# Counting stage of a graph network: one-hot masks of eight steps built by one two-operand bf16 comparison, steps interleaved in pairs

## What was changed

Eight steps' masks come from one `tensor_tensor` per mask instead of eight `tensor_scalar`. Its first operand is the ramp, now stored with each number twice and repeated over the four pairs of a lot; its second is the eight values, repeated over the 128 columns. The masks are stored so that the two steps of a pair alternate element by element, and TensorE reads every second element. The values are held in bf16 instead of fp32.

```diff
-    iob = sb("ciob", [P, P], BF16)
-    dhot, shot = sb("dhot", [P, RING, P], BF16), sb("shot", [P, RING, P], BF16)
+    PAIRS = LOT // 2
+    iob = sb("ciob", [P, P, 2], BF16)
+    dhot, shot = sb("dhot", [P, RING // 2, P, 2], BF16), sb("shot", [P, RING // 2, P, 2], BF16)
...
-        dve.tensor_copy(iob[:], k.iota)
+        dve.tensor_copy(iob[:], k.iota.unsqueeze(2).broadcast_to([P, P, 2]))
         dve.drain().then_inc(blank, 1)
+
+        def lot_of(values, lot):
+            return (values[:, lot * LOT:(lot + 1) * LOT].rearrange("p (a b) -> p a b", b=2).unsqueeze(2)
+                    .broadcast_to([P, PAIRS, P, 2]))
+        count = iob[:].unsqueeze(1).broadcast_to([P, PAIRS, P, 2])
         for lot in range(LOTS):
             wait(dve, done, LOT * lot + LOT - RING)
-            for n in range(lot * LOT, (lot + 1) * LOT):
-                dve.tensor_scalar(dhot[:, n % RING, :], iob[:], keys[:, n:n + 1], None, ALU.is_equal)
-                mm = dve.tensor_scalar(shot[:, n % RING, :], iob[:], locals_[:, n:n + 1], None, ALU.is_equal)
-            mm.then_inc(hot, 1)
+            a = lot * PAIRS % (RING // 2)
+            dve.tensor_tensor(dhot[:, a:a + PAIRS, :, :], count, lot_of(keys, lot), ALU.is_equal)
+            dve.tensor_tensor(shot[:, a:a + PAIRS, :, :], count, lot_of(locals_, lot), ALU.is_equal).then_inc(hot, 1)
...
                 n = lot * LOT + j
-                pe.matmul(pc[:, ds(at[j], 1), :], dhot[:, n % RING, :], shot[:, n % RING, :], start=False, stop=True,
+                r = n % RING // 2
+                pe.matmul(pc[:, ds(at[j], 1), :], dhot[:, r, :, n % 2], shot[:, r, :, n % 2], start=False, stop=True,
                           skip_group_check=True).then_inc(done, 1)
...
-            keys, locals_ = psb("keys", [P, STEPL]), psb("locals", [P, STEPL])
+            keys, locals_ = psb("keys", [P, STEPL], BF16), psb("locals", [P, STEPL], BF16)
```

## The computation

```python
def _L2_gnn_ref(x, edge_index, W, b):
    h = jnp.einsum('nd,od->no', x, W) + b
    row, col = (edge_index[0], edge_index[1])
    msgs = h[col]
    out = jax.ops.segment_sum(msgs, row, num_segments=h.shape[0])
    return out
...
    def _hconv(x, W, b, src, dst, n):
        ...
        m = jax.ops.segment_sum(xt[src], dst, num_segments=n) * Binv[:, None]
        out = jax.ops.segment_sum(m[dst], src, num_segments=n) * Dinv[:, None]
        return out + b
```

## Where the time went without the edit

| What | Value |
|---|---|
| median of three runs | 5164.54 us |
| profiled execution | 5164.91 us |
| span in its trace | 5163.1 us |
| TensorE busy, whole span | 3686.8 us (71%) |
| VectorE busy, whole span | 2399.2 us (46%) |
| ScalarE busy, whole span | 1353.4 us (26%) |
| `shot` comparisons (L1467), busy | 277.6 us in 1072 instructions |
| `dhot` comparisons (L1466), busy | 277.5 us in 1072 instructions |
| counting matmuls (L1482), busy | 161.0 us in 1072 instructions |
| granted TensorE clock, 2085 to 2432 us | 0.50 (the level of 1.2 GHz) |

### Its profile

How to read it: one execution, slowest core, us unless ns; L and a number is a source line. 1 busy time by engine, 2 the same in 40 slices (tenths; PEclk the granted TensorE clock), 3 DMA queues, 4 the chain that set the end, 5 groups by cost and what they waited for, 6 DMA issues and landing times. The chain is left out here.

```text
span 5163.1 us, 79964 instructions
## 1 busy us (share of the span) xinstructions
PE 3686.8 (71%) x22693; PEld 2857.0 (55%) x22694; DVE 2399.2 (46%) x7724; ACT 1353.4 (26%) x3470; POOL 1729.3 (33%) x1822
## 2 busy tenths in 40 slices
PE   4410077774499998443666659879899877977998
PEld 2310045551378864332445557659688666856877
DVE  6930066665522110998555541344222454554672
ACT  0000255550122223455333323224222200100122
POOL 4777677770777720000777710000000000001010
PEclk6555577875599999555787769769899988988999
DMA  2000144340100013111555510037100033323400
GB/s 99 21 3 3 47 107 107 106 103 10 38 4 3 3 72 136 50 61 63 148 148 148 140 24 13 2 105 216 47 0 0 2 109 106 122 94 103 131 36 25
DMA packets 307156, 356.07 MB, mean 69 GB/s; under 512 B 224240, under 2 KB 255302, under 8 KB 305408
## 3 DMA queue, kind: packets, MB, share of 16 engines
q1 hardware_dynamic: 237312, 233.68, 14.2%
q0 software_dynamic: 69632, 119.86, 9.2%
HBM read 273.77 MB, written 100.96 MB: 73 GB/s over the span
## 5 line engine op out<-in xcount | busy, mean ns | idle before, releaser
L1028 POOL DMA_INDIRECT rows<-table,meta_src x440 | 416.1, 946 | 731.0 <-PEq L1099 597.3
L416 POOL DMA_INDIRECT slots_src<-meta_dst,row_src x440 | 432.3, 983 | 258.5 <-issue 133.8
L2193 PEld LDWEIGHTS ph<-yT,w 128*128 128x128 f32 x4048 | 489.4, 193 | 41.6 <-issue 32.5
L2193 PE MATMUL ph<-yT,w 128*128 (+1 forms) x4048 | 504.8, 278 | 7.8 <-ACTq L2224 4.4
L2240 ACT ACTIVATE h<-ph,b 128x128 f32<-128x128 f32 x1000 | 285.8, 368 | 704.4 <-PE pm L2198 610.8
L1028 POOL DMA_INDIRECT rows<-table,meta_dst x440 | 416.1, 946 | 147.5 <-issue 118.8
L416 POOL DMA_INDIRECT slots_dst<-pay,row_dst x416 | 401.0, 964 | 186.8 <-issue 126.5
L2271 DVE TENSOR_TENSOR hm<-h,pm 128x512 f32<-128x512 f32 x200 | 137.5, 688 | 632.7 <-ACT h L2240 632.7
L1576 PE MATMUL po<-parts,block 128*128 128x256 f16 (+1 forms) x3750 | 417.9, 273 | 1.1 <-DVEq L1655 1.1
L2213 PE MATMUL po<-w,hm 128*128 128x256 f32 x1600 | 398.8, 392 | 0.9 <-DVE hm L2271 0.9
L1093 PE MATMUL pacc<-rows,oh 128*128 128x256 f32 x880 | 301.8, 495 | 131.5 <-ACT oh L1121 68.6
(11 more groups left out here) (430 smaller groups left out, 5871.2 us busy)
## 6 DMA issues: line engine op xcount, KB each, us to landing
block<-cells_src SPq DMA_DIRECT2D x75, 800.0 KB, 4.4
block<-cells_dst SPq DMA_DIRECT2D x50, 800.0 KB, 4.3
table<-row SPq DMA_DIRECT2D x25, 896.0 KB, 3.6
segments<-stage SPq DMA_DIRECT2D x163, 128.0 KB, 1.7
cells_src<-segments SPq DMA_DIRECT2D x652, 32.0 KB
cells_dst<-turned SPq DMA_DIRECT2D x25, 800.0 KB, 5.4
w<-in_f_w SPq DMA_DIRECT2D x4, 2048.0 KB, 9.6
rows<-table,meta_dst POOLq DMA_INDIRECT x440
```

The source lines that it names most:

```text
L416: pool.indirect_dma_start(out=S.slots, out_offset=bass.IndirectOffsetOnAxis(ap=S.row[:, c:c + 1], axis=0), in_=pay[:, c, :], in_offset=Non ...
L1028: pool.indirect_dma_start(out=rows[:, slot, :], out_offset=None, in_=table, in_offset=bass.IndirectOffsetOnAxis(ap=idx[:, n, field:field + ...
L2193: mm = pe.matmul(ph[g % 2][:, j, :], w1[:, c, n * P:(n + 1) * P], k.yT[:, c, ds(t * P, P)], start=(c == 0), stop=(c == KC - 1))
```

## Expected

With VectorE no longer the limit, ScalarE's 312 us, plus 15 us for its tie with TensorE and 4 us for the start, made a stage of about 331 us instead of 361: 5135 us, range 5119 to 5152 us.

## On the chip

The edit saved 0.54% of the run time.

The changed kernel takes 5136.55 us, the median of five runs (5134.53 to 5138.04), against 5163.9 us before (again the median of five runs, the three of the table above among them): a ratio of 0.9946 with a 95% interval of 0.9934 to 0.9957, or 27.4 us less. The profiled execution took 5138.04 us, its span is 5136.1 us.

What follows compares the result with a forecast made beforehand.

Steps and rivals of the forecast that it cites:

- Where the rest went: Counting stage: of the 160 us or more that VectorE sheds, most goes into waiting for ScalarE; the stage saves 30 us.
- The sum for ScalarE: Counting stage: 163 groups at 1.43 us plus 16 register-load pauses at 4.92 us make 312 us.
- the tie between the two engines: Counting stage: ScalarE and TensorE share four banks, so one's register loads partly stall the other; 15 us added.
- the start: Start of the counting stage: 4 us added to ScalarE's sum and the tie.
- The sum of 287 us for TensorE: Counting stage: 134 lots at 1.78 us plus 16 register-load pauses at 3.03 us make 287 us.
- The rate of the comparison: VectorE's masks in bf16 and adjacent: about half the time, 1.2 to 1.4 us a lot, 160 to 190 us in all.
- The slower comparison as a side case: VectorE's masks get no faster rate: 318 us plus a tail of some 12 us, more stalls, 15 to 25 us saved.
- The way to the other side: TensorE's step-of-two reads at half rate: 2.2 us per eight matmuls, 424 us, kernel about 5230 us; slower by over 0.2%: 0.10.

## Looking back

### Why the prediction was right, and which of its terms were off

**The main cause of the gain.** Before, VectorE set the pace of the counting stage with sixteen short comparisons a lot (eight counting steps), 2.60 us, without a rest; 90.8 us of TensorE's waits ended with a mask, and now 2.0 us do. Now a lot's masks take two comparisons that start 0.60 us apart, 1.2 us, and the pace is that of ScalarE and TensorE, which empty and fill four PSUM banks and stop to read wait targets into registers. The stage fell from 361.1 to 333.5 us, the kernel from 5163.9 to 5136.55 us. That the masks no longer count is shown by leaving nearly all of them out: 5137.82 us. That the register reads do is shown by writing the wait targets of both engines as constants: 5064.86 us.

**Where the rest went.** VectorE sheds 134 x (2.60 - 1.20) = 188 us, the kernel 27. Most of the difference is waiting: VectorE now stands 140.8 us before ring places that TensorE has not read yet. The prediction said so: a gain of 30 us, a stage of 331 us, 5135 us.

**The sum for ScalarE** (163 groups at 1.43 us and 16 register pauses of 4.92 us more than usual, 312 us) was close. With TensorE's wait targets as constants the stage took 311.4 us, but this agreement to the microsecond is luck. Those 311.4 us hold 4.6 us before ScalarE's first activation, and the pauses were sized too long: fifteen of them lasted 4.78 to 5.08 us, most of them 4.8, and the last one, which reads three targets instead of ten, 1.53 us. That is 72 us more than usual instead of 79, and about 305 us for ScalarE's work and pauses. Writing ScalarE's targets as constants instead gave 5114.63 us behind the fast masks, and no change in the kernel before (5165.69 against 5162.79 us beside it), where those pauses lay behind VectorE.

**The mis-sized term** is the tie between the two engines. The prediction added 15 us for it, guessed, and 4 us for the start. The start took 5 us. The tie cost more: in the changed kernel ScalarE waited about 24 us for TensorE beyond its usual 0.15 us a group, and without TensorE's pauses the stage fell by 22 us (333.5 to 311.4 us). So the tie was put 7 to 9 us too low and ScalarE's pauses 7 us too high, and 331 us came within 3 us of the 333.5 us measured because the two errors nearly cancel. The trace shows when the tie costs something: nearly all of ScalarE's extra waits (22.6 of 24.2 us) lie before 2280 us, where the two engines pause at different times; from there on they pause together, and one pause hides the other. How strongly the pauses weigh together was not seen either: without ScalarE's the kernel gains 21.9 us, without TensorE's 23.6 us, without both 71.7 us (5064.86 us). The sum of 287 us for TensorE was too low: with ScalarE's pauses gone TensorE took 296 us and the stage 309.4 us, with 4 us of start and a tail of 10 us in which ScalarE empties the last groups.

**The rate of the comparison** was expected at 1.2 to 1.4 us a lot; it is 1.2. A comparison of 128x1024 takes 692 or 684 ns where each pair of steps lies side by side, and 1216 ns where the second operand repeats one value with a step of zero; from start to start it is 0.60 and 1.14 us, as one comparison begins before the one ahead of it has ended. The Trainium skill (VectorE: DVE Perf Modes, What auto-detection actually checks) says that a `tensor_tensor` handles two elements a cycle at most, and only if every tensor is 16-bit with a step of one or minus one. By that rule the interleaved form gets the double rate and the other doesn't, and the two measured durations agree.

**The slower comparison as a side case** was put at 15 to 25 us saved. Without interleaving the kernel took 5138.37 us, 24.4 us less than the 5162.79 us of the kernel before beside it. The saving was as forecast, the way to it only in part: VectorE's 318 us with a tail of 12 us were to fill the stage, and they are 306 us (the forecast took the duration of a comparison where the distance of two starts counts), with VectorE itself waiting 13.3 us and the other two engines still setting the pace. It also shows that the interleaving itself brings nothing here that can be measured: 2.28 us a lot is already below the pace of the other two engines.

**The way to the other side**, TensorE's reads with a step of two at half rate, did not come. Eight weight loads took 1.00 us and eight matmuls 1.18 to 1.20 us, as before, at the same granted clock of 0.50 (the level of 1.2 GHz). No run shows them at the higher level.

### What to carry to other kernels

Before speeding up the engine that sets the pace, add up what the next ones need at their own rate, pauses included: the gain ends there, and the rest turns into waiting (188 us shed by VectorE, 27 us gained). A limit that lies close behind makes every further speed-up of the first engine worthless until it is moved itself. Here the interleaving nearly halved the comparison and left the kernel where it was, 5136.55 us with it and 5138.37 us without. But with both engines' wait targets as constants the stage takes 259.8 us, less than the 306 us that VectorE needs without interleaving; it would then matter, by this estimate, which no run tried. Where two engines with pauses hand buffers to each other, look at both sides: here the pauses of either engine alone were worth 22 to 24 us, a third of the 71.7 us for both.

### What was not expected of the hardware

Reading semaphore targets into registers is expensive: ten values hold ScalarE for 4.6 to 4.9 us, eight hold TensorE for about 3.0 us beyond the usual gap, in the counting stage of the changed kernel. Part of it is the load itself, and the two loads differ greatly. This is the view of the line that reads the targets, in the changed kernel, with min/median/max ns:

```profile
L1018 ACTq FUSED_REGOPS  x163: 147/147/165, 2084.7 to 2411.5; - x163
...
L1018 PEldq TENSOR_LOAD <-need x17: 589/592/1097, 2082.3 to 2387.7; - x17
L1018 ACTq TENSOR_LOAD <-ends x17: 683/2379/2392, 2082.4 to 2410.4; - x17
```

ScalarE's load of ten values, which lie four elements apart, takes 2379 ns, TensorE's of eight adjacent values 592 ns. The rest is register work for each value, of which the 147 ns operation is one. The engine alone does not make a load slow. Loads of other values elsewhere in the same execution show it:

```profile
L1010 PEldq TENSOR_LOAD <-spill x15: 846/2165/2169, 3372.9 to 4726.2; - x15
...
L1010 DVEq TENSOR_LOAD <-starti x5: 598/1181/1199, 1287.3 to 1294.3; - x5
```

The first are TensorE's, of nine adjacent values, 2165 ns at the median against 592 ns for eight. The second are VectorE's, of five adjacent values each: the one from the first and the one from the twenty-first place of their row took 608 and 598 ns, those from the sixth, eleventh and sixteenth 1181 to 1199 ns. So nine adjacent values can be nearly as slow as ten that lie apart, and VectorE's loads differ twofold by the place where they begin. What decides was not tried: no run moved the values.
